# A gated attention and expert kernel: rows loaded one stage earlier, first K and Q stacks written without DMA, half the out-projection moved forward

**Profile.** The page is one execution under the profiler, slowest core; times in us unless marked ns, Lnnn a source line. Parts: engine busy times, 40 slices in busy tenths (PEclk is TensorE's granted clock), DMA queues, the critical chain, the costliest instruction groups (busy, mean ns, idle before and its releaser), DMA issues. The chain is left out here.

```text
span 1329.6 us, 22155 instructions
## 1 busy us (share of the span) xinstructions
PE 1186.8 (89%) x6698; PEld 1026.4 (77%) x6699; DVE 907.8 (68%) x1564; ACT 756.8 (57%) x1429; POOL 505.4 (38%) x450
## 2 busy tenths in 40 slices
PE   6986699999975699999999999999964899999996
PEld 4565588888854588878887888788854899999995
DVE  5775466666636588758885888588746576766773
ACT  2112366666633488738873887477711566666663
POOL 0000122222233367526752675196501344444442
PEclk9995599999997799999999999999976999999998
DMA  8501576666714234314421442044137622222221
GB/s 281 231 0 64 211 250 235 227 239 243 239 58 140 51 81 111 72 23 96 113 67 25 96 114 50 18 95 105 40 134 290 222 36 36 35 39 32 39 36 24
DMA packets 50685, 149.48 MB, mean 112 GB/s; under 512 B 6624, under 2 KB 26848, under 8 KB 42432
## 3 DMA queue, kind: packets, MB, share of 16 engines
q1 hardware_dynamic: 39872, 131.64, 32.1%
q0 software_dynamic: 9792, 16.52, 6.4%
q10 hardware_dynamic: 960, 0.53, 0.1%
HBM read 97.42 MB, written 14.55 MB: 84 GB/s over the span
## 5 line engine op out<-in xcount | busy, mean ns | idle before, releaser
L1543 POOL TENSOR_TENSOR p_Pr<-p_Pr,p_den 128x1024 f32<-128x1024 f32 x128 | 242.3, 1895 | 247.7 <-DVE p_den L1428 247.6
L780 PE MATMUL ps<-e_Ws,e_xT 128*128 128x342 f32 (+1 forms) x1488 | 310.1, 358 | 2.7 <-DVE e_xT L919 2.7
L780 PEld LDWEIGHTS ps<-e_Ws,e_xT 128*128 128x128 f32 x1488 | 250.9, 192 | 23.9 <-issue 3.4
L1346 ACT CAST p_Ph<-ps 128x512 fp32r<-128x512 f32 x256 | 138.2, 591 | 79.5 <-PE ps L1224 78.8
L1436 DVE TENSOR_TENSOR p_Pl<-ps,p_Ph 128x512 fp32r<-128x512 f32 x256 | 164.3, 683 | 24.1 <-ACT p_Ph L1346 23.8
L1423 DVE TENSOR_REDUCE p_nmax<-ps 128x1 f32<-128x1024 f32 x128 | 154.7, 1208 | 21.5 <-PE ps L1215 21.5
L1215 PE MATMUL ps<-p_K,p_Q 128*128 128x512 f32 x512 | 146.2, 407 | 10.4 <-DMA p_Q<-p_qHL 10.4
L925 DVE TENSOR_TENSOR e_act<-e_act,ps 128x342 f32<-128x342 f32 (+1 forms) x124 | 71.6, 577 | 118.6 <-PE ps L780 113.4
L1336 ACT ACTIVATE p_Pr<-ps,p_nmax 128x1024 f32<-128x1024 f32 x128 | 144.3, 1127 | 14.1 <-DVE p_nmax L1423 13.4
L1224 PE MATMUL ps<-const,p_Pr 128*128 128x128 f32 x1024 | 136.9, 277 | 8.1 <-DVE p_Pl L1436 4.2
L914 DVE TENSOR_TENSOR e_Ws<-W_all,e_Ws 128x684 fp32r<-128x684 f32 x156 | 132.2, 869 | 16.1 <-ACT e_Ws L848 16.1
(11 more groups left out here) (208 smaller groups left out, 1889.9 us busy)
## 6 DMA issues: line engine op xcount, KB each, us to landing
e_W<-in_We SPq DMA_DIRECT2D x46, 1024.0 KB, 5.3
W_all<-in_We SPq DMA_DIRECT2D x8, 2136.0 KB, 15.0
p_K<-p_kHL SPq DMA_DIRECT2D x64, 256.0 KB, 4.5
p_Q<-p_qHL SPq DMA_DIRECT2D x64, 256.0 KB, 4.3
W_down<-in_We SPq DMA_DIRECT2D x1, 8192.0 KB, 24.3
p_kv<-p_hold SPq DMA_DIRECT2D x6, 512.0 KB, 5.9
X<-in_x SPq DMA_DIRECT2D x1, 2048.0 KB, 12.2
C<-in_ctx SPq DMA_DIRECT2D x1, 2048.0 KB, 17.2
```

The lines of the kernel that those rows point to most:

```text
L780: mm = pe.matmul(out, lhs(i, k), rhs(j, k), start=start and m == 0, stop=stop and m == len(parts) - 1)
L1346: act.copy(Ph[(t // 2) % 2][:, 4 * g:4 * g + 4, (t % 2) * P:(t % 2 + 1) * P], ps[:, BTA + g, :].rearrange("p (c q) -> p c q", q=P)).then_i ...
L1543: pool.tensor_tensor(Pr[t % 3][:], Pr[t % 3][:], den[:, t:t + 1].broadcast_to([P, KEYS]), ALU.mult).then_inc(s_norm, 1)
```

**Timings so far.**

| what | number |
|---|---|
| median of 3 runs | 1334.83 us |
| profiled execution, its time and its span | 1331.43 us, 1329.6 us |
| busy TensorE, VectorE, ScalarE, GpSimd | 89%, 68%, 57%, 38% |
| 384 to 411 us: TensorE busy, granted clock | 10.86 us of 27, 0.71 |
| 411 to 441 us: TensorE busy, granted clock | 17.71 us of 30, 0.80 |
| 441 to 465 us: TensorE busy, granted clock | 17.69 us of 24, 0.86 |
| 500 to 640 us: TensorE busy, granted clock | 134.77 us of 140, 1.00 |

**Task.**

```python
x = x + tanh(g_xattn[0]) * retention(layernorm(x), ctx)       # layer 0
x = x + tanh(g_ffn[0])   * moe_top1(layernorm(x))             # layer 0, 8 experts, width 1024
x = x + tanh(g_xattn[1]) * perceiver(ctx, layernorm(x))       # layer 1
x = x + tanh(g_ffn[1])   * moe_top2(layernorm(x))             # layer 1, 8 experts, width 682

def perceiver(x, latents):            # 8 heads of 64
    xn, zn = layer_norm(x, w, b), layer_norm(latents, w, b)
    kv_in = concat([xn, zn], axis=1)                          # 1024 keys
    q, k, v = heads(zn @ Wq), heads(kv_in @ Wk), heads(kv_in @ Wv)
    alphas = softmax(q * Dh ** -0.5 @ k.T)
    return merge(alphas @ v) @ Wout
```

**Change tried.**

- In the first expert stage the weight buffers 0 and 1 are the first and second half of a new tile Z, which lives on into attention; Ph has its own place. After the last scatter SyncE loads batch 0 of `made` into Z there; the other three batches are loaded when attention begins.
- VectorE normalises batch 0 of the context in the expert stage, too. GpSimd makes the last of three weight splits after the last scatter, and its 12 additions of attention only after the first latents are normalised.
- For the first head pair of batch 0, ScalarE and VectorE write the high and low parts straight into K2 and Q2.
- Value products 0 to 2 stand ahead of the latents' transposes. Layer-norm statistics of the batches 1 to 3 are made one tile a step, their chain at step 13 and 14, the square root at ScalarE's step 14 (before: at step 3 and 4).
- Query tiles 0 and 1 of the out-projection, and their additions, stand ahead of the last attention product.

```diff
-                W = [sb(f"W{i}", [P, DN.start]) for i in range(4)]
+                W = [self.Z[:, i * KT:(i + 1) * KT].rearrange("p t d -> p (t d)") for i in range(2)]
+                W += [sb(f"W{i}", [P, DN.start]) for i in range(2, 4)]
...
                     self.load_media(sp, 0)
+                    sp.wait_ge(G_low, units)
+                    for u in range(NY):
+                        sp.wait_ge(y_out[u], 16 * len(range(u, slots, NY)))
+                    self.load_made(sp, 0)
...
                     weighted_y(slots - 1, (slots - 1) % 2)
+                    if not resident:
+                        e.wait_ge(self.s_ctx, 16)
+                        for j in range(TB):
+                            self.normalise(e, self.ctx_n[:, j, :], self.ctx_n[:, j, :], j, self.cmean, self.crstd
+                                           ).then_inc(self.s_media, 1)
...
                     if not resident:
-                        split_low()
+                        split_low(0)
+                        split_low(1)
                     scatter(slots - 1, (slots - 1) % 2)
+                    if not resident:
+                        split_low(2)
...
+    def load_made(self, sp, b):
+        sp.dma_start(self.Z[:, b * TB:(b + 1) * TB, :],
+                     self.made[0:T * P, :].rearrange("(t p) d -> p t d", p=P)[:, b * TB:(b + 1) * TB, :]).then_inc(self.s_z[b], 16)
...
-                    for b in range(B):
-                        sp.dma_start(Ph[b // 2][:, b % 2 * TB:(b % 2 + 1) * TB, :].bitcast(F32),
-                                     made[:, b * TB:(b + 1) * TB, :]).then_inc(s_z[b], 16)
+                    for b in range(1, B):
+                        self.load_made(sp, b)
...
-                    stack(0, 0)
...
+                    def out_project(b, q):
+                        for p in range(HP):
+                            mm = pe.matmul(ps[:, q, 0:D], AT[:, p, q * P:(q + 1) * P], Wo[:, p, :],
+                                           start=p == 0, stop=p == HP - 1)
+                        mm.then_inc(y_ps, 1)
...
                     project(0, 0)
-                    values(0, 0)
+                    for c in range(3):
+                        values(0, c)
                     turn_kv(2)
                     turn_kv(3)
-                    values(0, 1)
-                    values(0, 2)
...
+                            if t == STEPS + 2:
+                                pe.wait_ge(o_sb, b * DOUBLES + DOUBLES)
+                                pe.wait_ge(s_exp, b * STEPS + STEPS - 1)
+                                pe.wait_ge(s_wo, 16)
+                                out_project(b, 0)
+                                out_project(b, 1)
                             if t >= 4 and t % 2 == 0:
                                 attend(b, (t - 4) // 2)
+                        pe.wait_ge(s_exp, b * STEPS + STEPS)
                         pe.wait_ge(o_sb, b * DOUBLES + DOUBLES + 1)
...
+                    def first_high(m):
+                        act.wait_ge(proj, m + 1)
+                        if m < 2:
+                            for j in range(2):
+                                act.copy(K2[0][j][j * DH:(j + 1) * DH, m * S:(m + 1) * S], ps[j * DH:(j + 1) * DH, BP, :]
+                                         ).then_inc(proj_h, 1)
+                            return
+                        for j in range(2):
+                            for half in range(2):
+                                act.mul(Q2[0][j][half * DH:(half + 1) * DH, 0, :], ps[j * DH:(j + 1) * DH, BP, :], DH ** -0.5
+                                        ).then_inc(proj_h, 1)
...
-                            if b == 0 and t == 4:
+                            if b == 0 and t == 14:
                                 self.ln_sqrt(act, slice(TB, T))
...
+                    def first_low(m):
+                        if m < 2:
+                            for j in range(2):
+                                e.wait_ge(proj_h, 2 * m + j + 1)
+                                own, other = slice(j * DH, (j + 1) * DH), slice((1 - j) * DH, (2 - j) * DH)
+                                cols = slice(m * S, (m + 1) * S)
+                                low = e.tensor_tensor(K2[0][j][other, cols], ps[own, BP, :], K2[0][j][own, cols].bitcast(F32),
+                                                      ALU.subtract)
+                            low.then_inc(proj_l, 1)
+                            return
+                        for j in range(2):
+                            e.wait_ge(proj_h, 4 + 2 * j + 2)
+                            own = slice(j * DH, (j + 1) * DH)
+                            for half in range(2):
+                                rows = slice(half * DH, (half + 1) * DH)
+                                low = e.scalar_tensor_tensor(Q2[0][j][rows, 1, :], ps[own, BP, :], DH ** -0.5,
+                                                             Q2[0][j][own, 0, :].bitcast(F32), ALU.mult, ALU.subtract)
+                            low.then_inc(proj_l if j else s_q_first, 1)
...
-                    e.wait_ge(self.s_ctx, 16)
-                    for j in range(TB):
-                        self.normalise(e, N4[:, j, :], N4[:, j, :], j, self.cmean, self.crstd).then_inc(s_media, 1)
...
-                            if b == 0 and c >= 4:
-                                tiles = range(TB + 3 * (c - 4), TB + 3 * (c - 3))
-                                e.wait_ge(s_new_pool, tiles[-1] - TB + 1)
-                                self.ln_tiles(e, X, tiles)
-                        inverse(b, 0)
+                            if c == 5:
+                                inverse(b, 0)
...
-                            if b == 0 and t == 3:
-                                self.ln_chain(e, link, self.stats, self.mean, self.rstd, slice(TB, T), twice=True)
+                            if b == 0 and 1 <= t <= T - TB:
+                                e.wait_ge(s_new_pool, t)
+                                self.ln_tiles(e, X, range(TB + t - 1, TB + t))
+                            if b == 0 and t == T - TB + 1:
+                                self.ln_chain(e, link, self.stats, self.mean, self.rstd, slice(TB, T), twice=True, later=True)
+                            if b == 0 and t == T - TB + 2:
+                                self.ln_rstd(e, link, self.rstd, slice(TB, T))
                                 e.sem_inc(s_lat_stat, 1)
+                            if t == STEPS + 2:
+                                add_y(b, 0)
+                                add_y(b, 1)
+                                if b == B - 1:
+                                    e.wait_ge(y_add, b * TB + 3)
+                                    self.ln_tiles(e, X, range(T - TB, T - 2))
...
+                    pool.wait_ge(s_lat, TB)
                     for t in range(TB, T):
```

More of the change, by code:

```diff
@@ L734, in raw @@
                     return W[:, bass.ds(ex * 2 + j % 2, 1), piece].rearrange("p a c -> p (a c)")
-                return W[j][:, piece]
+                return W[j][:, piece] if j < 2 else W[j][:][:, piece]
             def down(ex, j, c, cw):
@@ L768, in fetch @@
                                     sp.wait_ge(G_low, n + hf - 3)
-                                sp.dma_start(W[j + hf][:], W_dram[bass.ds(ex * 2 + hf, 1), :, 0:DN.start].rearrange(
+                                sp.dma_start(W[j + hf] if j + hf < 2 else W[j + hf][:], W_dram[bass.ds(ex * 2 + hf, 1), :, 0:DN.start].rearrange(
                                     "a p c -> p (a c)")).then_inc(w_in[j + hf], 16)
@@ L992, in unit, with split_low @@
                             scatter(s - 1, (j // 2 + 1) % 2)
[L994 to L998, removed]
+                    def split_low(w):
+                        pool.wait_ge(self.w_high, w + 1)
+                        pool.tensor_tensor(self.W_att[:, 1, w], self.W_raw[:, w], self.W_att[:, 0, w].bitcast(F32),
+                                           ALU.subtract)
                     gather(0, 0)
@@ L1033, in attention @@
         KQ = 8 * 16
+        FIRST = 5
         TURN = 2 * STEPS
@@ L1041, in attention @@
             sb = lambda name, shape, dt=F32: ctx.enter_context(nc.sbuf_tensor("p_" + name, shape, dt))
+            both = ctx.enter_context(nc.sbuf_tensor("p_Ph", [P, 2, KT, 2 * P], F32R, side="right"))
             kv = sb("kv", [P, 2, KC, KEYS], F32R)
@@ L1052, in attention @@
             Pr = [sb(f"Pr{i}", [P, KEYS]) for i in range(3)]
-            Ph = [sb(f"Ph{i}", [P, KT, 2 * P], F32R) for i in range(2)]
+            Ph = [both[:, i] for i in range(2)]
             Pl = [sb(f"Pl{i}", [P, KT, 2 * P], F32R) for i in range(2)]
@@ L1059, in attention @@
                      "exp", "rden", "norm", "turn", "ph", "pl", "o_ps", "o_low", "o_sb", "y_ps", "y_add",
-                     "new", "new_pool", "media", "lat", "lat_stat", "kv_turned", "kv_aff", "kv_high", "kv_low", "kv_in",
-                     "row_stat", "row_n", "row_turned", "row_t", "row_out", "rw")
```

(57 more changed lines are left out.)

**Effect.** Change in run time: -0.93%.

The kernel takes 1320.89 us (median of 4 runs, 1319.5 to 1322.85) against 1334.3 us beside it: a ratio of 0.9907, 95% interval 0.9887 to 0.9927. The profiled execution took 1321.86 us with a span of 1319.4 us. TensorE, VectorE, ScalarE and GpSimd are busy 90%, 69%, 58% and 38%.

What follows compares the result with a forecast made beforehand. TensorE at attention's start was taken as bound by a chain, not its own work. The terms 9.8 (first scores) + 3.5 (ramp) + 1 (statistics) - 1.3 = 13 us gave 1322 us, range 1315 to 1329.

Steps and rivals of the forecast that it cites:

- First scores: Start of attention in batch 0: first scores near 426.3 us, 9.8 us earlier.
- The chain freed by holding GpSimd: Layer-norm chain at attention's start: early rows, context normalised early and waiting GpSimd adds free about 3 us.
- The ramp: First steps of batch 0: 7 us gained from TensorE's waits, about 3.5 us given back in running steps, net 3.5.
- Ends of batches: End of each batch: out-projection's first half delays the last attention product; tail only reordered, 0 to 0.5 us worse each.
- 1 us of statistics gained: End of the last batch: about 1 us of statistics gained.
- The strongest way to slower: Statistics, table loads, earlier out-projection stall TensorE in steps and ends: 16 us given back, 1338 us; chance of slower 0.03.

**Why the prediction was right.**

**The outcome.** I had forecast 1322 us, with 1315 to 1329; it took 1320.89. The main cause is the idle time that went at attention's beginning, and the largest part of it is the copy by DMA: TensorE had waited 7.31 us for the first Q stack, and with that copy alone put back into the new kernel it waited 7.29 us again, was 6.4 us behind at the end of batch 0, and took 0.9950 of the old time instead of 0.9907. With the rows loaded, the context normalised and the last weight split made where they were before, it was 2.7 us behind at the same point, with the statistics in their old place 2.1 us; with two of the value products put back it was 4.2 us ahead. These four make 6.9 us, and the new kernel is 11.7 us ahead there (178.27 against 166.56 us from the last gating product of the expert stage): undoing a part alone measures it beside all the others, and the parts don't add up. How the remaining 4.8 us divide, no run shows.

**First scores: 9.8 us forecast, 6.85 measured.** This term was mis-sized. Up to the second projection the forecast was right (3.3 us forecast; 36.74 against 33.78 us is 2.96). From there to the first scores I had 8.3 us in place of 14.7; it took 10.84. I had taken the products from the second projection on at what they took before, which was the full clock. But the three value products that the change puts ahead of the latents' transposes leave TensorE idle 3.67 us just before it: the granted clock was 0.70 from 420.7 to 431.5 us, six products of the projection took 2.93 us instead of 1.65, and twelve behind them 4.49 instead of 2.88. In all six kernels with this order the idle time was 3.67 to 3.75 us and the six products took 2.92 or 2.93 us. With two of the value products put back behind the transposes the idle time was 1.31 us, the six took 1.65 us and the twelve 2.88, the stretch took 8.21 us, close to the 8.3, the first scores came 5.09 us earlier, and the kernel took 1315.85 us. The Trainium skill ("TensorE: Matmul & The Clock Gate", "What's actually happening") says that the throttled clock is the default and that activity releases it; the trace agrees with the direction, 0.70 here against 1.00 in the steps.

**The chain freed by holding GpSimd: 3 us of it forecast.** The size was right: without the hold the latents were ready 26.50 us after the last gating product, with it 23.22. But it brought nothing, and that didn't show in the sum, since I had let the value products set the second projection. The latents lay ready 5.85 us before TensorE came; without the hold the kernel took 0.9896 of the old time and the first scores came no later. With two of the value products put back TensorE came at 26.02 us, so there, by my estimate from these numbers, the hold would be worth half a microsecond.

**The ramp: 7 us gained, 3.5 given back.** Both sizes came close, but the second for another reason than mine. Measured: from the first scores to the first addition to AT (the tile that collects the attention outputs) 33.73 us became 25.06, 8.67 gained. With the statistics and their chain in their old place alone it took 31.94 us, so 6.88 of these are their place; what the other 1.8 are made of is open. From there to the end of batch 0 93.07 us became 96.88, 3.81 given back, 3.70 of them between the fourth and the sixth addition to AT, about step 13.

I had put the loss down to the statistics and to the square root's table loads. The trace shows another cause, VectorE's order: the seven operations of the layer-norm chain stand there ahead of the low parts of the turned probabilities (Pl), which TensorE waits for. VectorE, TensorE and ScalarE in the new kernel:

```profile
481.45 1.08 ACT L1393 CAST p_Ph<-ps 128x512 fp32r<-128x512 f32 x2 [0.26 <-PE ps L1248]
...
482.63 0.97 DVE L176 TENSOR_TENSOR ln_tmp<-stats 128x12 f32<-128x12 f32 x1
...
483.97 1.28 ACT L199 ACT_TABLE_LOAD   x1
...
484.68 0.17 DVE L183 TENSOR_SCALAR ln_tmp<-ln_tmp 128x12 f32<-128x12 f32 x1
485.00 1.29 DVE L1502 TENSOR_TENSOR p_Pl<-ps,p_Ph 128x512 fp32r<-128x512 f32 x2 [0.15 <-DVE ln_tmp L183]
485.26 0.21 ACT L199 ACTIVATE std<-ln_tmp 128x12 f32<-128x12 f32 x1
485.84 1.94 PE L1248 MATMUL ps<-const,p_Pr 128*128 128x128 f32 x8 [2.61 <-DVE p_Pl L1502]
486.96 0.59 ACT L1393 CAST p_Ph<-ps 128x512 fp32r<-128x512 f32 x1 [1.49 <-PE ps L1248]
...
488.42 1.28 ACT L1383 ACT_TABLE_LOAD   x1
489.72 1.12 ACT L1383 ACTIVATE p_Pr<-ps,p_nmax 128x1024 f32<-128x1024 f32 x1
```

The high parts (Ph) were there at 482.53 us, but the low parts began only at 485.00, behind the chain (482.63 to 484.85 us), and TensorE waited 2.61 us for them. The first table load runs beside the chain, and ScalarE then waits 1.49 us for TensorE: it delays nothing. Behind the second one three of the other kernels with this order show a wait of TensorE of 0.43 to 0.45 us, the new one none. All six kernels with the statistics moved stall 2.61 or 2.62 us here. In four of them these two intervals took 2.9 us more than before; in the new one, where the eight transposes behind the stall took 1.94 us instead of 1.16 at a clock of 0.83 over 482 to 492 us, 3.7. Before, the chain stood at step 3 and cost TensorE 3.48 us, there with VectorE waiting for the square root as well: most of that stall was moved and not removed. No run splits the chain over several steps, so what that would bring is not shown.

The two loads last 1.28 us each. The Trainium skill ("ScalarE: Activation LUTs", "What ACT_TABLE_LOAD costs") gives 1.283 us for a load, which agrees, and a drain of 1.38 us besides, which this trace doesn't show: the square root starts 0.01 us behind its load, and the load 0.02 us behind the operation before it.

With the statistics' old place alone put back, the first addition came 6.12 us later and the end of batch 0 only 2.10 us: a gain in the ramp of which two thirds are returned, where I had expected half.

**Ends of batches: 0 to 0.5 us worse each, 1 us of statistics gained.** In the mechanism right: the first half of the out-projection waits for the addition to AT and delays the last attention product, and the end of batch 0 takes 10.44 us in both kernels. The statistics gained 0.66 us (the routing's chain starts 1.59 instead of 2.25 us behind the last addition). What I had left out is the clock: the end of batch 2 lost 1.7 us to a clock of 0.87 in the new trace, and the last end gained 2.7 us, 14.40 us at 0.77 before against 11.71 at 1.00. With the out-projection put back undivided the last end had 0.87 and took 12.82 us, but with only the K and Q copies put back the divided one had 0.88 and took 13.41; whether the divided order keeps the clock up there stays open. That a loss of 1.7 and a gain of 2.7 us, neither of them forecast, nearly cancel is luck.

**The sum.** By the trace: 6.85 + 8.67 - 3.81 = 11.7 us to the end of batch 0, 2.8 lost over batches 1 to 3 (1.7 at the end of batch 2, the other 1.1 in the steps of batch 2, unexplained), 2.7 and 0.66 gained at the end: 12.3 us, against 13 forecast and 12.4 by the ratio of the times (0.0093 of 1334.3). A first term 3 us too large met a ramp 1.7 us too small and ends that came out 0.8 us better. So the places were right, and that the sum came within 1 us is in part luck.

**The strongest way to slower** had 16 us given back inside the steps and ends. 3.8 us were in the steps of batch 0, and 2.8 over batches 1 to 3.

**What to carry to other kernels.**

Where one small transfer stands alone between two engines and nothing else can run, writing its few rows with more, smaller engine operations can be worth more than their own time: here 6.4 us. Before moving work ahead of a product to fill time, ask what the product's result releases: here two value products ahead of the latents' transposes cost 4 to 5 us, through idle time behind them and the clock that it took along. When small work is moved into full steps, look at what stands behind it on its engine: the twelve statistics, one a step, were hardly seen (0.1 us outside the two intervals about step 13), while the chain of seven, put into one step ahead of an operation that TensorE waits for, stopped TensorE 2.6 us. And a part undone alone is measured beside all the others: the sum of such experiments need not be the whole.

**What the runs showed that I had not expected.**

- A tiny VectorE operation can last as long as the GpSimd operation beside it: 1.13 us for a sum of 128x4 that overlaps GpSimd's subtraction from 406.36 us on (1.26 us), 0.17 us for the next one, which starts when that has ended.
- Twelve products took 4.49 us in the new kernel and 2.88 us in the one that differs only in the order of two value products well ahead of them; TensorE's idle time before the second projection was 3.67 us in the one and 1.31 us in the other. In the other five kernels, with 3.67 to 3.75 us of idle time there, the twelve took 2.88 to 4.41 us, the 2.88 with the K and Q copies by DMA, where the next wait is 1.40 us and not 2.09. Where the loss falls, and how much it is, shifts from kernel to kernel.
- The granted clock at the end of a batch differs between batches of one execution with equal work (1.00 for batch 0, 0.87 for batch 2). With one part undone, each of the six kernels too had ends of 10.8 us and of 12.3 us or more among its batches 0 to 2. A difference of 2 us in one profile is no evidence for a reordering there.
